# A decoder layer on one core: the next batch's self-attention stacks issued by ScalarE

## Chip, core and metric

One core of a Trainium2 chip runs the whole program. The metric is the device time of one execution in microseconds; lower is better. 

## What is computed

The reference is one pre-norm decoder layer over 8 sequences of 100 tokens, width 512, 16 heads of 32:

```python
x = x + attn(layernorm(x), ...)            # rope, decay, softmax, head norm, gate
x = x + xattn(layernorm(x), ctx, ctx, ...) # 722 context rows for each sequence
x = x + ffn(layernorm(x), ...)             # 8 experts, best by reconstruction, adapter
```

Of these, the part that the change touches is the self-attention's scores: for each head, `Q K^T / sqrt(32)` plus a decay term, softmax, times V. The products Q and K (after rope) of all batches are computed at the start and stored to DRAM as two f16 planes (a high part and a rest). Before a batch's scores are computed, they are brought back as stacks: three planes' worth of 32 rows one above the other, so that one product over 96 rows gives the sum of three partial products.

## The kernel before

Five engines (TensorE PE, ScalarE ACT, VectorE DVE, GpSimd POOL and the sync engine SP, which issues the DMAs) each follow a list of steps written out by hand: `FIRST`, then `ORDER` once for each of five periods, then `LAST`. A step is a task, a number and a batch, as `sexp3` of batch 4. `AHEAD` says for which batch a task in a period works: the self-attention tasks run two batches ahead, keys and values one ahead, the cross-attention in the current one. Engines meet only through semaphores; each engine takes its list strictly in order. `ready_of(task, arg, n)` is the count of `pj_ready` at which TensorE's product of that step is done.

The names that matter:

- `ss0` to `ss2` (SP): the self-attention stacks of the next batch. `self_stack(n, g)` at L565 waits for the stores of Q and K and issues two DMAs (L569) for the block g of 32 rows, one into `q1` and one into `k1`; each moves 100 KB in rows of 100 f16 values. Before it, SP waits at L682 for the last scores of batch n, as these read the same tiles.
- `sscore0` to `sscore3` (PE, L1517): scores of four heads each; `sscore0` waits for both stacks. VectorE adds the decay (L1189, whose products `sbias` GpSimd makes at L734) and takes the maxima (`smax`, L1197); ScalarE takes the exponentials (`sexp`, L904, four instructions for a step); `strans` turns them (PE L1523, ACT L910, DVE L1200) and `sout` multiplies by V.
- `c` (ACT L862, POOL L720): the context of a batch split in two planes. `k` (PE L67, ACT L870, DVE L1133) and `v` (PE L67, ACT L881, DVE L1139): cross-attention keys and values, first half of the result by ScalarE, the rest by VectorE, which needs ScalarE's part and then frees the PSUM bank.
- `M` (PE L1470): scores of one head against 722 context rows into the one PSUM buffer `MX`; VectorE takes their maximum (L1146) and only then may TensorE write the next `M`. `X` (DVE L1154) and `W` spread the maxima. `S` (PE L1486, ACT L896 and L899, POOL L725): transposed scores and their exponentials. `O` (PE L1498, L1500; DVE L1162): times V.
- `sgate` (DVE L1244) multiplies the normed output by the gate; `nproj` (PE L67, ACT L938, DVE L1269) is the cross-attention query; `kst` (SP L562, waits at L634) and `qs` (SP L641) stack keys and queries for `M`.

In a period the lists run, around the change:

```python
"PE":  ... k3 M5 strans0 k4 O0 S1 M6 k5 M7 k6 M8 S2 strans1 O1 W1 M9 ...
"ACT": ... k3 strans0 c4 sexp3 c5 k4 S1 k5 k6 S2 strans1 sturn W1 ...
"DVE": ... snew smax3 M5 k3 strans0 M6 k4 sgate M7 k5 X1 M8 k6 M9 ...
"POOL": c0 sbias0 sbias1 sbias2 c1 sbias3 c2 c3 S0 snew S1 c4 S2 ...
"SP":  c0 c1 smean c2 c3 ss0 ss1 kst0 kst1 c4 ss2 kst2 qs0 c5 ...
```

In `FIRST` the order differs. `sexp3` of batch 0 is followed on ScalarE by `strans0`, `strans1`, that of batch 1 by `H7`, `v2`, `nturn`, that of batch 2 by `nproj` of batch 1. On TensorE, `sscore0` of batch 1 comes right after `strans3` of batch 0, and `sscore0` of batch 2 right after `strans3` of batch 1.

The five PSUM banks of the projections are given out in turn; a product waits until the bank's last reader (mostly VectorE) is done.

Of the kernel before, what the change touches and what calls it, by code (L numbers as in the profile page):

```python
# [30 lines left out]
B, T, E = 8, 100, 512  # L31
H, HD = 16, 32
# [5 lines left out]
HALF = B // 2  # L38
# [12 lines left out]
QPLANES = (0, 0, 1)  # L51
KPLANES = (0, 1, 0)
# [175 lines left out]
NG = H // GROUP  # L228
# [20 lines left out]
QK = [(w, j, hf) for hf in range(2) for w in range(2) for j in range(2)]  # L249
# [95 lines left out]
def program(nc, d, keep):  # L345

    with ExitStack() as ctx:
# [29 lines left out]
        q1 = view(own, 0, (P, H, P), F16)  # L377
        k1 = view(own, 4096, (P, H, P), F16)
# [93 lines left out]
        a_qout, a_vout, a_gst = ([sem(f"{n}_stored{i}") for i in range(2)] for n in ("qk", "v1", "gate"))  # L472
# [65 lines left out]
        def piece(i):  # L538
# [7 lines left out]
                return d["w"]["dec"][:, 2 * j:2 * j + 2], flat.rearrange("p (n e) -> p n e", n=2), dec[:, :, 2 * j:2 * j + 2]  # L546
            return d["w"]["base"][:, 2 * j:2 * j + 2], flat.rearrange("p (c e) -> p c e", c=2), base[:, :, 2 * j:2 * j + 2]

        @block.sync
        def _(sp):  # L550

# [8 lines left out]
            def key_stack(pair, g):  # L560
                for r in range(HPC):
                    sp.dma_start(kst[HD * g:HD * (g + 1), 2 * HPC * pair + r:2 * HPC * (pair + 1):HPC, 0:S],  # L562
                                 keys[HD * r:HD * (r + 1), 2 * pair:2 * pair + 2, KPLANES[g], :]).then_inc(s_kst[pair], 16)

            def self_stack(n, g):  # L565
                for i in range(2):
                    sp.wait_ge(a_qout[i], 16 * len(QK) // (2 if n < HALF else 1))
                for stack, src, planes, s in ((q1, d["q1"], QPLANES, s_self[0]), (k1, d["k1"], KPLANES, s_self[1])):
                    sp.dma_start(stack[HD * g:HD * (g + 1), :, 0:T],  # L569
                                 src[planes[g], :, bass.ds(n * T, T)].rearrange("(h w) t -> w h t", w=HD)).then_inc(s, 16)  # L570

            def self_values(n):
                tiles_stored(sp, a_vout, n)
# [9 lines left out]
            for task, arg, n in STEPS["SP"]:  # L583
                if task == "gx":
                    sp.dma_start(xa[:, 2 * arg:2 * arg + 2], d["xt"][:, 2 * arg:2 * arg + 2]).then_inc(a_x[arg], 16)
                elif task == "gl":
                    after(sp, a_wlo, arg - NSTA + 1)
                    sp.dma_start(astage[:, arg % NSTA], half(arg)[0]).then_inc(a_w[arg % NSTA], 16)
                elif task == "gc":
                    context(0)  # L590
                    context(1)
                elif task == "Hs":
                    w, j, hf = QK[arg]
                    sp.wait_ge(a_qlo, arg + 1)
                    for pl_ in range(2):
                        sp.dma_start((d["q1"], d["k1"])[w][pl_, 2 * P * j:2 * P * (j + 1), hf * NT:(hf + 1) * NT]
                                     .rearrange("(p a) t -> p a t", a=2), qhl[:, arg % 2, pl_]).then_inc(a_qout[arg % 2], 16)
                elif task == "Vo":
                    sp.wait_ge(a_vlo, arg + 1)
                    m = ROWS_OF[arg]  # L600
                    sp.dma_start(d["v1"][P * arg:P * arg + m], vbuf[0:m, arg % 2].rearrange("t h w -> t (h w)")
                                 ).then_inc(a_vout[arg % 2], 16)
                elif task == "Go":
                    sp.wait_ge(a_gout, arg + 1)
                    m = ROWS_OF[arg]
                    sp.dma_start(d["gate"][P * arg:P * arg + m], gout[0:m, arg % 2]).then_inc(a_gst[arg % 2], 16)
                elif task == "go":

                    sp.wait_ge(s_initd, 4)
                    for g in range(3):  # L610
                        self_stack(0, g)
                    self_values(0)
                elif task == "gg":

                    sp.wait_ge(a_dv, 6)
                    self_gate(0)
                elif task == "gr":
                    for name, r in (("bv", 4), ("gamma", 1), ("beta", 2), ("bo", 3)):
                        sp.dma_start(rows[name][:, :], d["rows"][r:r + 1, :].broadcast_to((T, E))).then_inc(s_const, 16)
                elif (task, arg) == ("late", 1):  # L620
                    for i in range(2):
                        sp.wait_ge(a_vout[i], 16 * ((NTILE + 1 - i) // 2))
                        sp.wait_ge(a_qout[i], 16 * len(QK))
                    for name, r in (("xbv", 5), ("xbo", 6)):
                        sp.dma_start(rows[name][:, :], d["rows"][r:r + 1, :].broadcast_to((T, E))).then_inc(s_xrows, 16)
                elif task == "c":
                    context(NCX * n + arg + 2)
                elif task == "kst":
                    pair = arg // 3
                    if n == 0:  # L630
                        sp.wait_ge(s_init, 2)
                    sp.wait_ge(s_klo, NKU * n + C * (pair + 1))
                    if n >= 1:
                        sp.wait_ge(st_ready, ST_AT["S", H // 2 * (pair + 1) - 1, n - 1] + 2)  # L634
                    key_stack(pair, arg % 3)
                elif task == "qs":
                    if n == 0:
                        sp.wait_ge(s_init, 4)
                    sp.wait_ge(s_q2lo, C * (n + 1))
                    for g in range(3):  # L640
                        sp.dma_start(qst[HD * g:HD * (g + 1), n % 2, arg:H:HPC, 0:T],  # L641
                                     q2[HD * arg:HD * (arg + 1), QPLANES[g], :, :]).then_inc(s_qst[arg], 16)
                elif task == "smean":
                    after(sp, s_x2out, 16 * (n - 2))
                    self_x(n)
                elif task == "tproj":
                    if n < XC:
                        sp.wait_ge(s_x2, n + 1)
                        sp.dma_start(d["x2"][n], x1[:, n % 3]).then_inc(s_x2out, 16)
                elif task == "xl":  # L650
                    sp.wait_ge(pj_ready, context_read(B - 2))
                    sp.wait_ge(s_x2out, 16 * (n + 1))
                    sp.dma_start(xc[:, n], d["x2"][n]).then_inc(s_xc[n], 16)
                elif task == "l":
                    if arg < STAGES:
                        sp.wait_ge(s_sout, NG * B)
                    else:
                        sp.wait_ge(s_wlo, arg - STAGES + 1)
                    sp.dma_start(piece(arg)[1], piece(arg)[0]).then_inc(s_l[arg % STAGES], 16)
                    if arg == len(PIECES) - 1:  # L660
                        sp.wait_ge(st_ready, ST_AT["S", H - 1, B - 2] + 2)
                        sp.dma_start(conn[:, :], d["connected"]).then_inc(s_cin, 16)
                        sp.dma_start(iota[:, :], d["iota"]).then_inc(s_cin, 16)
                elif task == "ad":
                    k = n % NAD
                    sp.wait_ge(s_sel, n // HALF + 1)
                    if n < NAD:

                        sp.wait_ge(pv_done, H * B)
                    else:  # L670
                        sp.wait_ge(s_adlo, 2 * (n - NAD + 1))
                        sp.wait_ge(s_mid, 2 * (n - NAD) + 1)
                    a = sp.value_load(sel[0:1, n:n + 1], min_val=0, max_val=NA - 1)
                    for dst, src in ((wd32[k], d["w"]["down"]), (wu32[k], d["w"]["up"])):
                        sp.dma_start(dst, src[a]).then_inc(s_ad[k], 16)
                elif task == "up":
                    sp.wait_ge(s_res, n + 1)
                    sp.dma_start(d["out"][n], x_of(n)).then_inc(s_out, 16)
                elif n + 1 >= B:
                    continue  # L680
                elif task == "ss":
                    sp.wait_ge(pj_ready, ready_of("sscore", NG - 1, n))  # L682
                    self_stack(n + 1, arg)
                elif (task, arg) == ("sout", NG - 1):
                    sp.wait_ge(s_sout, NG * (n + 1))
                    self_values(n + 1)
                elif task == "sgate":
                    sp.wait_ge(s_vec, vec(n, "gated"))
                    self_gate(n + 1)
# [100 lines left out]
        def _(act):  # L790
# [8 lines left out]
            for task, arg, n in STEPS["ACT"]:  # L799
# [101 lines left out]
                elif task == "sexp":  # L901
                    act.wait_ge(s_smax, NG * n + arg + 1)
                    for h in range(GROUP * arg, GROUP * (arg + 1)):
                        ins = act.activation(sc[:, h], sc[:, h], ACT.Exp, bias=mx1[:, h:h + 1])  # L904
                    ins.then_inc(s_sexp, 1)
                elif task == "strans":
                    act.wait_ge(pj_ready, ready_of(task, arg, n))

# [781 lines left out]
```

## Time and profile before

| | us |
|---|---|
| median of 3 runs | 715.68 |
| lowest, highest | 712.3, 716.83 |
| the profiled execution | 716.1 |
| its span in the profile | 714.3 |
| PE busy | 660.7 |
| VectorE busy | 540.3 |
| ScalarE busy | 486.6 |
| GpSimd busy | 441.4 |
| granted TensorE clock, mean | 0.993 |

Busy time is the sum of an engine's instructions; issuing of DMAs and waiting on semaphores are not in it. In a timeline row the first number is the start in us from the span's start, the second the duration, then the engine (a q behind the name is the engine's instruction queue, which issues DMAs), the line of the kernel, the operation and its tiles, and in brackets the engine's idle time before it and what ended that. Consecutive instructions of one line are merged, with their count.

### The profile page before, as it was taken

Reading aid. Unit: us, or ns where it says so; the run is one execution under the profiler, and the core shown is the slowest. Engines: PE = TensorE matmul, PEld = TensorE weight load, DVE = VectorE, ACT = ScalarE, POOL = GpSimd, SP = SyncE. Lnnn points to the kernel's source line nnn. Section 1 sums busy time; section 2 is a strip of 40 time slices with the busy share of each in tenths; the row PEclk is TensorE's granted clock in tenths of the full one; section 3 lists DMA queues with packets and bytes.
Section 4 is the critical chain, followed back from the end, with each engine's and each line's share of the span. In section 5 each row is a group of like instructions: output and inputs, shape, how many; then the busy total and the mean of one; then the engine's idle time right before and its main releaser. Section 6 shows DMA issues by size and latency. Waiting matters only on the chain.

```text
span 714.3 us, 17718 instructions
## 1 busy us (share of the span) xinstructions
PE 660.7 (92%) x6421; PEld 413.7 (58%) x6421; DVE 540.3 (76%) x1033; ACT 486.6 (68%) x1236; POOL 441.4 (62%) x488
## 2 busy tenths in 40 slices
PE   1799999999999999999999999999999989879897
PEld 1454555657656766666666676666556656545443
DVE  5898967888479749758956973994697688688864
ACT  4645666458857767776775777677376889885733
POOL 1143529437756686685677667668464669978840
PEclk9999999999999999999999999999999989999999
DMA  8678647560563354045245415404523331200213
GB/s 222 201 218 194 173 134 200 133 149 13 116 144 73 74 120 116 14 105 157 36 89 136 86 43 121 124 1 96 152 88 72 75 99 32 89 1 1 61 30 123
DMA packets 82291, 73.43 MB, mean 103 GB/s; under 512 B 45405, under 2 KB 71261, under 8 KB 82206
## 3 DMA queue, kind: packets, MB, share of 16 engines
q1 hardware_dynamic: 81444, 71.87, 39.3%
q8 instruction: 52, 0.85, 0.5%
q10 hardware_dynamic: 762, 0.44, 0.3%
q14 instruction: 33, 0.27, 0.1%
HBM read 42.83 MB, written 9.24 MB: 73 GB/s over the span
## 4 chain that ended last, share of the span: by engine, by line
PE 60%; DVE 21%; POOL 7%; issue 6%; DMA 3%; ACT 2%; SPq 1%; DVEq 0%; POOLq 0%; ACTq 0%
PE b_ps L67 44%; DVE b_mx L1146 5%; PE b_ps L1470 4%; PE b_ps L1486 3%; PE b_ps L1498 3%; POOL b_late L725 2%; DMA b_self<-in_xt 2%; DVE b_late L1052 1%; DVE b_keys L1133 1%; PE b_ps L1546 1%; DVE k_xWq L1069 1%; PE b_ps L1500 1%; POOL k_ch L781 1%; POOL b_keys L770 1%; PE b_ps L1523 1%
## 5 line engine op out<-in xcount | busy, mean ns | idle before, releaser
L725 POOL TENSOR_TENSOR b_late<-b_late 128x300 f16<-128x300 f32 x256 | 199.7, 804 | 97.0 <-ACT b_late L899 96.5
L1146 DVE TENSOR_REDUCE b_mx<-b_ps 100x1 f32<-100x722 f32 x128 | 115.4, 902 | 27.4 <-PE b_ps L1470 26.3
L67 PE MATMUL b_ps<-k_xWkv,k_ch 128*128 128x512 f16 (+1 forms) x576 | 132.0, 379 | 0.0
L67 PE MATMUL b_ps<-k_ch,k_xWkv 128*128 128x361 f16 x768 | 129.9, 319 | 1.1 <-DVE k_xWkv L1052 1.0
L896 ACT ACTIVATE b_late<-b_ps 128x300 f32<-128x300 f32 x256 | 109.9, 429 | 23.8 <-PE b_ps L1486 22.8
L899 ACT ACTIVATE b_late<-b_ps 128x300 f16<-128x300 f32 x256 | 112.2, 438 | 1.9 <-PE b_ps L1498 1.2
L720 POOL TENSOR_TENSOR k_ch<-b_cst,k_ch 128x361 f16<-128x361 f32 x64 | 59.5, 930 | 81.7 <-ACT k_ch L862 81.7
L67 PEld LDWEIGHTS b_ps<-k_ch,k_xWkv 128*128 128x128 f16 x768 | 73.4, 98 | 42.9 <-DVE b_keys L1133 1.5
L67 PEld LDWEIGHTS b_ps<-k_xWkv,k_ch 128*128 128x128 f16 (+1 forms) x576 | 56.2, 101 | 56.9 <-issue 0.4
L67 PE MATMUL b_ps<-b_late 128*128 128x400 f16 (+2 forms) x360 | 73.8, 361 | 1.5 <-DVE b_late L1047 1.3
L1470 PE MATMUL b_ps<-b_late 96*128 96x361 f16 x256 | 61.9, 323 | 11.6 <-DVE b_mx L1146 10.0
L870 ACT ACTIVATE b_keys<-b_ps,cols 128x361 f16<-128x361 f32 x64 | 35.9, 560 | 45.2 <-PE b_ps L67 44.6
L1486 PE MATMUL b_ps<-b_late 128*128 128x100 f16 x768 | 56.1, 209 | 1.8 <-ACT b_late L887 1.1
L67 PEld LDWEIGHTS b_ps<-b_late 128*128 128x128 f16 (+1 forms) x360 | 34.6, 99 | 35.3 <-issue 6.0
L1486 PEld LDWEIGHTS b_ps<-b_late 128*128 128x128 f16 x768 | 43.0, 98 | 12.7 <-DVE b_self L1200 1.6
L734 POOL TENSOR_TENSOR b_self<-pd,ld 100x400 f32<-100x400 f32 x32 | 31.0, 975 | 22.8 <-DVE b_self L1189 13.4
L904 ACT ACTIVATE b_self<-b_self,b_mx 100x100 f32<-100x100 f32 x128 | 37.0, 366 | 7.6 <-DVE b_mx L1197 7.6
L994 ACT ACTIVATE b_v<-b_v 128x400 f32<-128x400 f32 x64 | 33.2, 534 | 13.1 <-DVE b_v L1322 11.6
L67 PE MATMUL b_ps<-b_keys,k_xWkv 128*128 128x400 f16 x192 | 37.7, 332 | 4.2 <-POOL b_keys L770 3.2
L1133 DVE SCALAR_TENSOR_TENSOR b_keys<-b_ps,cols,b_keys 128x361 f16<-128x361 f32 x64 | 37.4, 584 | 4.3 <-ACT b_keys L870 4.3
L862 ACT ACTIVATE k_ch<-b_cst 128x361 f16<-128x361 f32 x64 | 32.2, 505 | 7.3 <-PE b_ps L67 4.9
L1470 PEld LDWEIGHTS b_ps<-b_late 96*128 96x128 f16 x256 | 20.8, 99 | 25.8 <-issue 9.1
(254 smaller groups left out, 1427.2 us busy)
## 6 DMA issues: line engine op xcount, KB each, us to landing
b_late<-b_keys SPq DMA_DIRECT2D x192, 90.2 KB, 2.2
b_cst<-in_ctx SPq DMA_DIRECT2D x64, 180.5 KB, 3.1
b_self<-q SPq DMA_DIRECT2D x24, 100.0 KB, 3.4
b_self<-k SPq DMA_DIRECT2D x24, 100.0 KB, 3.8
b_late<-b_q SPq DMA_DIRECT2D x96, 25.0 KB, 1.9
b_self<-in_w_enc SPq DMA_DIRECT2D x4, 512.0 KB, 4.1
b_self<-in_w_dec SPq DMA_DIRECT2D x4, 512.0 KB, 3.7
b_self<-v SPq DMA_DIRECT2D x8, 203.1 KB
```

The costliest lines, as they stand in the source:

```text
L67: mm = pe.matmul(out, stationary(a, c), moving(b, c), start=(start and i == 0), stop=(stop and i == len(steps) - 1))
L720: pool.tensor_tensor(dst[:, 1], cst[:, hf], dst[:, 0], ALU.subtract).then_inc(s_clo, 1)
L725: pool.tensor_tensor(pl[:, arg % 2, half, 0:T], p32[:, (2 * H * n + 2 * arg + t) % 3], ph[:, arg % 2, half, 0:T], ALU.subtract).then_inc(s ...
L870: act.activation(keys[:, oc, 0, hf * SH:(hf + 1) * SH], ps[:, bank_of(task, arg, n), 0:SH], ACT.Identity, bias=cols[:, 3 * C + oc:3 * C + ...
L896: act.activation(p32[:, (2 * H * n + 2 * arg + t) % 3], src, ACT.Exp, scale=SC).then_inc(s_p32, 1)
L899: act.activation(ph[:, arg % 2, t * KT // 2:(t + 1) * KT // 2, 0:T], src, ACT.Exp, scale=SC).then_inc(st_free, 1)
L904: ins = act.activation(sc[:, h], sc[:, h], ACT.Exp, bias=mx1[:, h:h + 1])
L994: act.activation(sq2[:, arg % C], err[:, i % 2], ACT.Square, scale=1.0 / WS).then_inc(s_sq, 1)
L1133: dve.scalar_tensor_tensor(out=keys[:, oc, 1, cut], in0=ps[:, bank_of(task, arg, n), 0:SH], scalar=cols[:, 3 * C + oc:3 * C + oc + 1], in1 ...
L1146: dve.tensor_reduce(mx[:, arg:arg + 1], ps[0:T, MX:MX + 2, 0:SH], AX.XY, ALU.max).then_inc(mx_done, 1)
L1470: mm = pe.matmul(ps[:, MX + hf, 0:SH], qst[0:96, n % 2, arg, :], kst[0:96, arg, hf * SH:(hf + 1) * SH], start=True, stop=True)
L1486: mm = pe.matmul(ps[:, bank, k * T:(k + 1) * T], kst[:, arg, kt * P:(kt + 1) * P], qst[:, n % 2, arg, 0:T], start=True, stop=True)
```

## The change

The function `self_stack` takes the issuing engine as its first argument and moves out of the sync engine's block. Batch 0's stacks are still issued by SP, in the step `go`. Those of batches 1 to 7 are no longer issued by SP in `ss0`, `ss1`, `ss2`; those steps stay in the lists and do nothing. ScalarE issues all six DMAs of them, one after the other, right behind the four exponentials of `sexp3` of the batch before, with the same waits. The lists of all engines are as they were.

```diff
+        def self_stack(eng, n, g):
+
+            for i in range(2):
+                eng.wait_ge(a_qout[i], 16 * len(QK) // (2 if n < HALF else 1))
+            for stack, src, planes, s in ((q1, d["q1"], QPLANES, s_self[0]), (k1, d["k1"], KPLANES, s_self[1])):
+                eng.dma_start(stack[HD * g:HD * (g + 1), :, 0:T],
+                              src[planes[g], :, bass.ds(n * T, T)].rearrange("(h w) t -> w h t", w=HD)).then_inc(s, 16)
+
@@ in the sync engine's block
-            def self_stack(n, g):
-                for i in range(2):
-                    sp.wait_ge(a_qout[i], 16 * len(QK) // (2 if n < HALF else 1))
-                for stack, src, planes, s in ((q1, d["q1"], QPLANES, s_self[0]), (k1, d["k1"], KPLANES, s_self[1])):
-                    sp.dma_start(stack[HD * g:HD * (g + 1), :, 0:T],
-                                 src[planes[g], :, bass.ds(n * T, T)].rearrange("(h w) t -> w h t", w=HD)).then_inc(s, 16)
@@ step go
                     for g in range(3):
-                        self_stack(0, g)
+                        self_stack(sp, 0, g)
@@ step ss
-                elif task == "ss":
-                    sp.wait_ge(pj_ready, ready_of("sscore", NG - 1, n))
-                    self_stack(n + 1, arg)
@@ ScalarE, step sexp
                     ins.then_inc(s_sexp, 1)
+                    if arg == NG - 1 and n + 1 < B:
+
+                        act.wait_ge(pj_ready, ready_of("sscore", NG - 1, n))
+                        for g in range(3):
+                            self_stack(act, n + 1, g)
```

## Rows read from the trace of the kernel before

**Rows 1.** The page: the span, and the chain that ended last by engine.
```profile
span 714.3 us, 17718 instructions
PE 60%; DVE 21%; POOL 7%; issue 6%; DMA 3%; ACT 2%; SPq 1%; DVEq 0%; POOLq 0%; ACTq 0%
```

**Rows 2.** Waits of the sync queue: waited for, us in total, times, longest.
```profile
SPq L634 <- PE b_ps L1486: 122.1, 9, 22.2
```

**Rows 3.** The stacks' issues at L569: ns min/median/max; then landing times.
```profile
L569 SPq DMA_DIRECT2D b_self<-q x24: 317/382/780, 63.8 to 429.4; - x24
L569 SPq DMA_DIRECT2D b_self<-k x24: 480/488/1517, 64.2 to 429.8; - x24
...
DMA to landing us min/median/max: 2.5/3.7/5.3
```

**Rows 4.** Timeline of TensorE, then the chain (start, us, what), batch 3's first scores.
```profile
204.44 0.69 PE L1517 MATMUL b_ps<-b_self 96*128 96x100 f16 x12 [0.66 <-DMA b_self<-k]
...
204.89 2.08 POOL b_self L734 x2
```

**Rows 5.** Timeline of ScalarE's queue: first and last of its seven issues.
```profile
0.75 0.39 ACTq L792 DMA_DIRECT2D ident<-in_ident  x1
...
3.77 0.42 ACTq L795 DMA_DIRECT2D pd<-in_pos_diff  x1
```

**Rows 6.** Timeline of ScalarE: `sexp3` of batch 4, then `k4`.
```profile
281.97 1.18 ACT L904 ACTIVATE b_self<-b_self,b_mx 100x100 f32<-100x100 f32 x4 [0.95 <-DVE b_mx L1197]
...
283.45 0.54 ACT L870 ACTIVATE b_keys<-b_ps,cols 128x361 f16<-128x361 f32 x1
```

**Rows 7.** Timeline of VectorE there: a product, `k4`, `sgate`, the maximum of `M7`.
```profile
280.76 0.69 DVE L1239 TENSOR_TENSOR b_og<-b_og,b_small 100x512 f32<-100x512 f32 x1
...
284.47 0.59 DVE L1133 SCALAR_TENSOR_TENSOR b_keys<-b_ps,cols,b_keys 128x361 f16<-128x361 f32 x1
284.97 1.01 DVE L1244 SCALAR_TENSOR_TENSOR b_og<-b_og,b_gate 100x512 f32<-100x512 f32 x1
285.90 0.90 DVE L1146 TENSOR_REDUCE b_mx<-b_ps 100x1 f32<-100x722 f32 x1
```

**Rows 8.** The chain in that stretch: `M8`.
```profile
287.49 0.31 PE b_ps L1470 x2
```

**Rows 9.** Timelines in batch 3's stretch: ScalarE, VectorE twice, GpSimd, TensorE (`M8`).
```profile
221.67 0.55 ACT L870 ACTIVATE b_keys<-b_ps,cols 128x361 f16<-128x361 f32 x1
...
223.38 2.67 DVE L1244 SCALAR_TENSOR_TENSOR b_og<-b_og,b_gate 100x512 f32<-100x512 f32 x1
225.97 0.90 DVE L1146 TENSOR_REDUCE b_mx<-b_ps 100x1 f32<-100x722 f32 x1
...
224.03 1.47 POOL L725 TENSOR_TENSOR b_late<-b_late 128x300 f16<-128x300 f32 x2
...
227.02 0.47 PE L1470 MATMUL b_ps<-b_late 96*128 96x361 f16 x2 [0.99 <-DVE b_mx L1146]
```

**Rows 10.** Batch 1: timeline of ScalarE (`sexp3`); the chain (`sscore0` of batch 2).
```profile
127.69 1.17 ACT L904 ACTIVATE b_self<-b_self,b_mx 100x100 f32<-100x100 f32 x4
...
132.56 0.18 PE b_ps L1517 x4
```

**Rows 11.** Timelines behind `sexp3` of batch 2: ScalarE, VectorE (`nproj`); the chain.
```profile
179.49 1.05 ACT L938 ACTIVATE b_q<-b_ps,cols 128x100 f16<-128x100 f32 x4
...
180.57 1.01 DVE L1269 SCALAR_TENSOR_TENSOR b_q<-b_ps,cols,b_q 128x100 f16<-128x100 f32 x4 [0.52 <-ACT b_q L938]
...
182.63 0.43 DVE b_late L1162
```

**Rows 12.** Batch 0: timeline of ScalarE (`sexp3`); the chain (V products, `sscore0`).
```profile
82.84 1.18 ACT L904 ACTIVATE b_self<-b_self,b_mx 100x100 f32<-100x100 f32 x4 [1.23 <-DVE b_mx L1197]
...
84.58 5.18 PE b_ps L67 x24
...
90.77 0.18 PE b_ps L1517 x4
```

## The prediction

> **What bounds the kernel now.** I read the page first. The chain that ended last lies on TensorE for 60% and on VectorE for 21%; DMA holds 3%, ScalarE 2% and the sync queue 1% [rows 1]. So neither the queue that loses work nor the engine that gains it sets the end today. What counts is how soon a later ScalarE hands its delay to one of the two engines that do. The second view is the sync queue's own waits: 122.1 us of nine waits at L634, the key stack's wait, the longest 22.2 us [rows 2]. What the sync queue saves per batch mostly falls into that wait. Then I read each place where the new issues land: the four exponentials of `sexp3` and the rows that follow them on ScalarE, VectorE and TensorE, seven places in all (batches 0 to 6).
>
> **What is removed.** Each of seven batches takes six issues off the sync queue; with batch 0's own six, which stay, they are 24 of q and 24 of k, median 382 and 488 ns [rows 3]. Three of each are 2.6 us, some 2.9 with the gaps. Most of these 20 us is worth nothing, because it ends in the wait of [rows 2]. One place could pay. At 204.44 TensorE waited 0.66 us for the k stack of batch 3, the only such wait; now that stack is begun some 20 us sooner. But the chain passes that stretch through GpSimd's two `sbias` products, 204.89 to 206.97, on which VectorE's next step waits [rows 4]. So I count 0 for it, and 0.7 as the bound on the gain.
>
> **What is added.** After `sexp3`, ScalarE meets waits that are already true (the scores of group 3 fed the very maxima that `sexp3` used, and batch 0's stacks have passed the first condition on the stores) and then six issues. ScalarE's own only issues in the trace are the seven at the start, 0.75 to 4.19, so 0.49 us each [rows 5], and six are 2.95 us. The sync engine's medians agree, and I take D = 2.95 us per batch, 21 us in all. The lower bound is an issue that begins while the four exponentials still run: they last 1.18 us [rows 6], so D could be as small as 1.8. The upper bound is six issues that each wait for one of sync's. The slowest stack issue was 1.52 us, 1.0 above its median [rows 3]; half of that on each issue is 3 us more, so D up to 6 where both queues issue.
>
> The Trainium skill ("Perfetto Trace Analysis", section on the HWDGE DMA instruction) says that the descriptor generator is shared by the issuing sequencers and locked for exclusive use, and that the sequencer is free only once descriptors are made. By that rule ScalarE pays all of D and more when sync is issuing. The start of this trace, where both queues issue, shows ScalarE at 0.49 us each [rows 5], so little lock time there.
>
> **Where D goes, place by place.** Behind `sexp3` in batches 3 to 6 stand `c5`, `k4`, `S1`, `k5`. `c5` only feeds GpSimd much later. `k4` matters. ScalarE's half of `k4` ran 283.45 to 283.99 [rows 6]; with D it ends at 286.94, and VectorE's half, which waits for it, starts at 286.98 in place of 284.47 [rows 7]: 2.5 us late. Behind it on VectorE are `sgate` and the maximum of `M7`, and TensorE may not write `M8` before that maximum is read. `sgate` took 1.01 us here, partly beside GpSimd; a product of the same shape took 0.69 just before [rows 7], and with `S1` late GpSimd should be idle, so I take 0.69. Then `M7`'s maximum starts at 288.1 instead of 285.90 and lasts 0.9, and 0.15 later (the gap in [rows 9]) `M8` starts, at 289.15. The chain has it at 287.49 [rows 8]. **Cost: 1.65 us** in batch 4, and batch 5 shows the same pattern 60 us later.
>
> Batches 3 and 6 are kinder. There `sgate` took 2.67 us, 223.38 to 226.05, beside GpSimd's back-to-back work, and `M8` waited 0.99 us for the maximum begun at 225.97 [rows 9]. `k4` on ScalarE ends at 222.22, so 225.17 with D; VectorE's half runs to 225.7, `sgate` then takes 0.69 beside an idle GpSimd, and the maximum starts at 226.4. **Cost: 0.4 us each.** If it meets `S1`'s two subtractions (1.47 us) instead, 1.9.
>
> Batch 1 is the worst. The exponentials end at 128.86, the last k issue starts at 131.3, and with a landing of 3.7 us (2.5 to 5.3 [rows 3]) it is there at 135.0. The chain has TensorE at `sscore0` of batch 2 at 132.56 [rows 10]. **Cost: 2.5 us** (1.3 to 4.1 by the landing). `v2` on ScalarE comes D late too, and so does the next use of its bank; both delays lie in the same stretch of TensorE, and only the later one counts.
>
> Batch 2: ScalarE's `nproj` at 179.49 goes to 182.44, VectorE's four steps from 180.57 to 183.52; VectorE had some 0.6 us free before 182.63, where the chain enters it [rows 11]. **Cost: 2.35 us.**
>
> Batch 0: the exponentials end at 84.02, so the copies of the transposes come 2.7 us late, but two V products of 5.18 us on TensorE cover them. The last k issue starts at 86.5 and lands at 90.2 (89.0 to 91.8); the chain has `sscore0` at 90.77 [rows 12]. Between 0 and 1.0 I take 0.3. **Cost: 0.3 us.**
>
> Sum: 0.3 + 2.5 + 2.35 + 2 x 0.4 + 2 x 1.65 = 9.25 us. The profiled run was 716.1 us (span 714.3 [rows 1], 1.8 us around it), 0.4 above the median of 715.68: 716.1 + 9.25 - 0.4 = 724.95, so **725 us**.
>
> **Rivals.**
> 1. *The issue overlaps the exponentials* (D = 1.8). Every cost falls by 1.15 or to nothing: batch 1 costs 1.3, batch 2 1.2, batches 4 and 5 0.5 each, batch 0 nothing, and batches 3 and 6 gain 0.7 each because `sgate` slips into an idle GpSimd: sum 2.1, 718 us, which a measurement of this kernel (1%) can't tell from no change. For it: the issues wait for nothing that the exponentials do. Against it: no row shows ScalarE issuing under its own work.
> 2. *ScalarE waits for the descriptor generator or ports clash*. In batches 1 and 2 the sync queue issues all through the stretch. With D = 6 there, 3 us more in each, 725 + 6 = 731 us. The start rows [rows 5] speak against it. It is what the Trainium skill's lock rule above would give.
> 3. *Not slower*: the delayed ScalarE costs nothing, as `k4` reaches VectorE in time, and the clash at `sgate` goes. It decides if D is under 0.5 us. Then `M8`'s wait of 0.99 [rows 9] is gained in batches 3 and 6, and at most 0.7 at 204 us [rows 4]: 713 us. For it only that ScalarE sits on 2% of the chain; against it [rows 6] and [rows 7], where VectorE takes `k4` 0.5 us after ScalarE has it.
> 4. *No effect at all*: the change does what it says, but shifts sit in slack that I took for none: 716 us.
>
> **How the numbers follow.** Forecast 0.56, rival 1 0.22, rival 2 0.12, rival 3 0.06, rival 4 0.04. The forecast's own spread is 722 to 729: batch 1 can give back 1.2 or cost 1.6 more, batch 0 0.7 more, `sgate` 1.5 more in each of two. The range to hold 8 in 10 goes from 717 to 731; it leaves out rivals 3 and 4 and half of 2. The bound of 1% is 722.8 us. Slower by over 1%: rival 2 and nine tenths of the forecast, 0.62. Within 1%: the rest of the forecast, rivals 1 and 4, and half of rival 3, 0.35. Faster by over 1%: what is left of rival 3, 0.03, as it would need more than its own price.
>
> **What would show it.** In the profile after: six issue rows on the scalar queue between the last exponential and the next ScalarE step, 2.9 us from first to end; idle time on VectorE before `k4` of some 2 us; TensorE idle before `M8` by some 1.6 us in batches 4 and 5 and little more than now in 3 and 6; a wait for the q or k stack at batch 2's `sscore0` of 2 to 3 us; sync's waits at L634 longer by about what it no longer issues. I am wrong if the issues overlap the exponentials, if `sgate` keeps its 1.0 to 2.7 us, or if the stacks land much sooner than 3.7 us on a queue of their own.

## The result and the profile after

The changed kernel takes **730.4 us** (median of 6 runs, 724.63 to 731.54) against 715.19 for the kernel before (6 runs in the same session, 712.3 to 716.83): a ratio of 1.0194, 95% interval 1.0161 to 1.0227. The profiled execution took 730.95 us, 14.85 more than the 716.1 of before. Four of the six executions lie between 729.85 and 731.54 us with a mean granted clock of 0.983 to 0.986; the other two took 724.63 and 725.12 us at 0.991 and 0.988, so what follows takes apart one of the four.

The page of the changed kernel: the span, and the chain that ended last by engine and by line.

```profile
span 729.2 us, 17718 instructions
...
PE 54%; DVE 22%; issue 7%; POOL 7%; DMA 4%; ACTq 3%; ACT 2%; SPq 1%; DVEq 0%; POOLq 0%
PE b_ps L67 40%; DVE b_mx L1149 5%; PE b_ps L1473 4%; PE b_ps L1489 3%; ACTq L554 3%; POOL b_late L723 3%; PE b_ps L1501 2%; DMA b_self<-in_xt 2%; DVE k_xWq L1072 2%; DVE b_late L1055 1%; DMA b_self<-k 1%; POOL k_ch L779 1%; PE b_ps L1549 1%; PE b_ps L1503 1%; DVE b_keys L1136 1%
```

Against [rows 1], TensorE's share of the chain fell from 60% to 54%, and two new members stand in it: ScalarE's queue at the stack issues (L554), 3%, and a transfer of a k stack, 1%.

The stacks' issues at L554, who waited for them, and their landing; then the sync queue's longest waits (columns as in [rows 2] and [rows 3]).

```profile
L554 ACTq DMA_DIRECT2D b_self<-q x21: 309/444/2332, 83.7 to 420.6; - x21
L554 ACTq DMA_DIRECT2D b_self<-k x21: 509/512/1597, 84.1 to 421.1; - x21
...
  PE b_ps L1520: 3.5, 2
...
DMA to landing us min/median/max: 2.5/3.8/7.3
```

```profile
SPq L635 <- PE b_ps L1489: 138.1, 13, 23.2
```

An issue costs ScalarE's queue about what it cost sync's [rows 3]: medians of 0.44 and 0.51 us against 0.38 and 0.49, and two over 0.8 us, 2.33 and 1.60. TensorE now waits for a stack twice, 3.5 us in all. Sync's wait grew from 122.1 [rows 2] to 138.1 us: what sync no longer issues, it waits.

Timeline of ScalarE in batch 4, where [rows 6] showed `k4` one step behind the exponentials. Below it the last issues of batch 0, then of batch 2.

```profile
296.00 0.38 ACT L902 ACTIVATE b_self<-b_self,b_mx 100x100 f32<-100x100 f32 x1 [0.95 <-DVE b_mx L1200]
296.08 0.31 ACTq L554 DMA_DIRECT2D b_self<-q  x1
...
296.55 0.63 ACT L902 ACTIVATE b_self<-b_self,b_mx 100x100 f32<-100x100 f32 x2
...
298.58 0.51 ACTq L554 DMA_DIRECT2D b_self<-k  x1
299.14 0.50 ACT L860 ACTIVATE k_ch<-b_cst 128x361 f16<-128x361 f32 x1 [1.96 <-issue]
299.55 0.55 ACT L868 ACTIVATE b_keys<-b_ps,cols 128x361 f16<-128x361 f32 x1
```

```profile
85.86 2.33 ACTq L554 DMA_DIRECT2D b_self<-q  x1
88.22 0.62 ACTq L554 DMA_DIRECT2D b_self<-k  x1
88.89 0.90 ACT L913 ACTIVATE b_self<-b_ps 100x400 f16<-100x400 f32 x2 [4.06 <-issue]
...
190.75 1.60 ACTq L554 DMA_DIRECT2D b_self<-k  x1
192.54 0.58 ACT L941 ACTIVATE b_q<-b_ps,cols 128x100 f16<-128x100 f32 x2 [2.68 <-issue]
```

The first issue begins 0.08 us after the first exponential, not behind the last: two of the six run under the exponentials, and a third begins there (at 297.03; the last exponential ends at 297.18). So the engine itself is idle for 1.96 us in batches 4 to 6, 2.24 in batch 3, 2.38 in batch 1, and 2.68 and 4.06 where one issue was long.

What follows on VectorE: `v2`, `nproj`, then batch 4 as in [rows 7].

```profile
136.63 0.69 DVE L1142 TENSOR_TENSOR b_v<-b_ps,b_v 128x512 f16<-128x512 f32 x1 [1.93 <-ACT b_v L879]
...
193.62 1.01 DVE L1272 SCALAR_TENSOR_TENSOR b_q<-b_ps,cols,b_q 128x100 f16<-128x100 f32 x4 [3.17 <-ACT b_q L941]
...
300.13 0.60 DVE L1136 SCALAR_TENSOR_TENSOR b_keys<-b_ps,cols,b_keys 128x361 f16<-128x361 f32 x1 [1.55 <-ACT b_keys L868]
300.64 0.68 DVE L1247 SCALAR_TENSOR_TENSOR b_og<-b_og,b_gate 100x512 f32<-100x512 f32 x1
```

And on TensorE: the five kinds of new idle time.

```profile
92.92 0.34 PE L1520 MATMUL b_ps<-b_self 96*128 96x100 f16 x4 [1.34 <-DMA b_self<-k]
...
137.38 0.29 PE L1526 MATMUL b_ps<-ident,b_self 100*100 100x100 f32 x1 [1.20 <-DVE b_v L1142]
...
140.04 0.49 PE L1520 MATMUL b_ps<-b_self 96*128 96x100 f16 x4 [2.12 <-DMA b_self<-k]
...
194.69 0.72 PE L1489 MATMUL b_ps<-b_late 128*128 128x100 f16 x6 [1.38 <-DVE b_q L1272]
...
302.28 0.47 PE L1473 MATMUL b_ps<-b_late 96*128 96x361 f16 x2 [0.77 <-DVE b_mx L1149]
```

In batch 3 the wait at `M8` is nearly that of [rows 9], 1.05 us against 0.99. A smaller one is new, at `M6`:

```profile
235.33 0.48 PE L1473 MATMUL b_ps<-b_late 96*128 96x361 f16 x2 [0.28 <-DVE b_mx L1149]
...
241.06 0.47 PE L1473 MATMUL b_ps<-b_late 96*128 96x361 f16 x2 [1.05 <-DVE b_mx L1149]
```

`M6` of batch 3 waits for a maximum that VectorE began at 234.37, before ScalarE's first issue of that batch (234.58). So that batch's issues didn't cause it. Ahead of that maximum two small VectorE steps took 0.74 and 0.68 us (231.59, 232.36) in place of 0.17 each.

All these waits together don't add up to 14.9 us. The rest is in the granted clock. Three stretches of the changed kernel, then the same work in the kernel before (columns: us from the start, length, busy time and instructions of PE, PEld, DVE, ACT and POOL, TensorE's granted clock as a share of full, DMA share, GB/s).

```profile
92.90:96.50 3.60, 3.58 (x26) 1.76 (x27) 3.14 (x9) 1.00 (x2) 0.85 (x1) 0.75 0.17 64
138.00:147.00 9.00, 6.96 (x68) 5.99 (x69) 3.28 (x10) 2.20 (x7) 3.71 (x4) 0.62 0.63 152
194.00:206.00 12.00, 10.10 (x118) 7.12 (x119) 5.94 (x15) 9.29 (x28) 8.39 (x12) 0.72 0.59 114
```

```profile
85.00:96.00 11.00, 11.00 (x95) 6.05 (x93) 8.60 (x20) 4.88 (x9) 0.85 (x1) 1.00 0.44 140
134.00:146.00 12.00, 12.00 (x93) 7.00 (x91) 9.73 (x22) 3.29 (x9) 3.50 (x4) 1.00 0.45 111
182.00:206.00 24.00, 21.65 (x285) 14.64 (x283) 11.95 (x24) 16.02 (x42) 18.60 (x24) 1.00 0.63 139
```

Before, TensorE had its full 2.4 GHz in all three places. After, each group of stalls is followed by a stretch at 1.2 GHz: by the trace's clock record 94.7 to 98.1, 139.1 to 145.9 and 197.1 to 204.0. Both kernels have two more such stretches late: 519.8 to 523.2 and 574.4 to 581.2 before, 535.0 to 538.4 and 593.1 to 596.5 after. The second is 3.4 us longer before, and the changed kernel gets part of its loss back there. The second of each, before and then after:

```profile
574.40:581.20 6.80, 5.50 (x53) 4.18 (x54) 5.58 (x10) 5.65 (x16) 3.38 (x4) 0.50 0.28 88
...
593.10:596.50 3.40, 3.40 (x33) 2.28 (x30) 2.64 (x5) 3.20 (x10) 2.34 (x3) 0.50 0.02 5
```

How far the same TensorE instruction is shifted between the two traces splits the loss (start before, start after, difference, all us; read from the two timelines):

```
 79.05   79.86    0.81   offset from the start of the program
 90.66   92.96    2.31   batch 0, the stall on the k stack
 94.10   98.04    3.94   1.2 GHz
132.03  137.38    5.34   batch 1, v2 late
132.40  140.04    7.64   batch 1, the stall on the k stack
136.58  146.98   10.41   1.2 GHz
182.75  194.69   11.94   batch 2, nproj late
189.36  203.95   14.59   1.2 GHz
216.59  229.94   13.34   given back
221.54  235.33   13.78   M6 of batch 3
227.02  241.06   14.04   M8 of batch 3
287.32  302.28   14.96   M8 of batch 4
347.63  363.52   15.89   M8 of batch 5
398.11  413.65   15.55   given back
403.32  419.31   15.99   M6 of batch 6
408.79  424.77   15.98   M8 of batch 6
575.70  591.57   15.87   late; only the kernel before is at 1.2 GHz here
577.80  592.95   15.14   end of that work
710.09  724.94   14.86   end
```

Stalls: 1.5 + 1.35 + 2.3 + 1.5 in batches 0 to 2, less 1.25 given back by 230 us; 0.93 each at `M8` of batches 4 and 5; 0.70 and 0.43 net in batches 3 and 6, which come from `M6` and the product behind it (0.63 each), as `M8` itself adds 0.07 and -0.20; less 0.34 given back ahead of batch 6. That is 8.1 us with rounding. (Where the table doesn't show what stood just ahead of a row, it was 3.99 at 132.03, 13.97 at `M8` of batch 3 and 16.18 at that of batch 6.) Work at 1.2 GHz: 1.6 + 2.8 + 2.65 = 7.05 us. With the offset of 0.8 that makes the 16.0 at 425 us. Behind it 1.1 go back. Of these, 0.7 lie between 575.7 and 577.8, where the kernel before has its clock at 1.2 GHz and the changed one doesn't yet. So the clock's net share is rather 6 us than 7, and the end stands at 14.9.

### The profile page after: what moved, and what is told of

The parts are those of the page before. It is cut to its first block, busy times and chain, and to the rows that moved or that the text cites. A ratio compares the mean times of both kernels' runs of the same rounds, so it can differ in the third digit from the quotient of the medians.

```text
span 729.2 us, 17718 instructions
## 1 busy us (share of the span) xinstructions
PE 668.8 (92%) x6421; PEld 417.4 (57%) x6421; DVE 536.9 (74%) x1033; ACT 485.7 (67%) x1236; POOL 440.6 (60%) x488
## 4 chain that ended last, share of the span: by engine, by line
PE 54%; DVE 22%; issue 7%; POOL 7%; DMA 4%; ACTq 3%; ACT 2%; SPq 1%; DVEq 0%; POOLq 0%
PE b_ps L67 40%; DVE b_mx L1149 5%; PE b_ps L1473 4%; PE b_ps L1489 3%; ACTq L554 3%; POOL b_late L723 3%; PE b_ps L1501 2%; DMA b_self<-in_xt 2%; DVE k_xWq L1072 2%; DVE b_late L1055 1%; DMA b_self<-k 1%; POOL k_ch L779 1%; PE b_ps L1549 1%; PE b_ps L1503 1%; DVE b_keys L1136 1%
## 5 line engine op out<-in xcount | busy, mean ns | idle before, releaser
L67 PE MATMUL b_ps<-k_ch,k_xWkv 128*128 128x361 f16 x768 | 131.5, 322 | 1.1 <-DVE k_xWkv L1055 1.0
L67 PE MATMUL b_ps<-b_late 128*128 128x400 f16 (+2 forms) x360 | 76.3, 370 | 1.5 <-DVE b_late L1050 1.3
```

The source lines that it names most:

```text
L67: mm = pe.matmul(out, stationary(a, c), moving(b, c), start=(start and i == 0), stop=(stop and i == len(steps) - 1))
```

## Experiments

Theory A: what ScalarE's late steps and the later stacks hold up on TensorE, and the clock that falls behind it. Theory B: in the runs that split the batches, an equal cost in each of the seven places; in `only2`, contention of the moved transfers alone. The kernel before ran beside all of these: 715.8 us in the median, single executions from 712.8 to 720.7. The trace of a run is that of one of its executions, not always a typical one.

**Which batches pay.** ScalarE issues the stacks in some batches only, sync in the others as before.

```diff
-                    if arg == NG - 1 and n + 1 < B:
+                    if arg == NG - 1 and n + 1 < B and n < 3:     # only3to6: n >= 3
+                elif task == "ss" and n >= 3:                     # only3to6: n < 3
+                    sp.wait_ge(pj_ready, ready_of("sscore", NG - 1, n))
+                    self_stack(sp, n + 1, arg)
```

> ScalarE issues the stacks only behind sexp3 of batches 0, 1 and 2; those behind batches 3 to 6 go back to the sync engine. Theory A (short stalls of TensorE behind ScalarE and behind the late stacks in batches 0 to 2, each followed by a stretch at half the granted clock, make most of the loss): by the step by step shift of TensorE between the two traces, batches 3 to 6 add 2.6 us of the 15, so this kernel keeps 12 to 13 us over the kernel before, 727 to 728 us, with three half-clock stretches before 210 us. Theory B (every one of the seven places costs about the same, by ScalarE's held time): 3/7 of 15.2 us, 721.7 us.

> The other half: ScalarE issues only behind sexp3 of batches 3 to 6, the sync engine the rest. Theory A: 2.6 to 3.5 us over the kernel before, 718 to 719 us, and no half-clock stretch between 30 and 500 us. Theory B: 4/7 of 15.2, 8.7 us, 724 us.

Measured: 726.79 us for batches 0 to 2 (1.0130, 1.0089 to 1.0171) and 718.93 for 3 to 6 (1.0037, 1.0009 to 1.0065): 11.0 and 3.1, together 14.1 of the 15. Both fit A and exclude B. Batches 0 to 2 repeat the three stretches at 1.2 GHz (95.9, 140.3 and 198.3 us); with 3 to 6 alone none appears in the trace before 577.0 us, although TensorE waits 0.78 us at `M8` in batches 4 and 5. But that trace is of an execution of 714.41 us, the fastest of ten. The four up to 715.92 us had a mean granted clock of 0.995 to 0.998, the six from 718.91 us on 0.989 to 0.992, so slow stretches may hold much of the 3.1 us of the median, and no trace shows where.

`only0to2` also sets a better mark for batches 3 and 6 than the kernel before does. There sync issues, `M6` waits 0.29 us in both batches as in the changed kernel (0.28), and `M8` then waits for nothing where it waited 0.99: TensorE gains 0.95 us in each. Beside this, the issues of the changed kernel cost 1.2 us in batch 3 and 0.95 in batch 6. Then one batch at a time:

> ScalarE issues the stacks behind sexp3 of batch 0 alone, the sync engine all the others. Theory A: a stall of 1.0 to 1.6 us at sscore0 of batch 1 for the stack, then one half-clock stretch of some 3.4 us that costs 1.6: 3 us over the kernel before, 718.5 us. Theory B: 15.2/7, 2.2 us without a clock step.

> Behind batch 1 alone. Theory A: 3 to 4 us of stalls (a bank, then the stack), one half-clock stretch of some 6.8 us that costs 2.7 to 3.4: 6.4 us over the kernel before, 721.5 us. Theory B: 2.2 us, 717.5 us.

> ScalarE issues the stacks in batch 2 only. Theory A with the clock: a TensorE stall of 1.4 on VectorE's q step, a stretch of some 7 us at 1.2 GHz behind it (2.2 us), 1.1 given back by 230 us: 718.0 to 719.0, and only0 + only1 + only2 add to about what only0to2 cost (11.0 us), within 2 us. Theory B (contention of transfers, nothing from ScalarE's occupation): within 0.7 of before.

Measured: 720.27 (one run), 721.69 (one run), and 717.47 (1.0019, 0.9989 to 1.0048), so 4.5, 5.9 and 1.7 us, 12.1 against the 11.0 of all three. A single execution of the kernel before has come out anywhere from 712.8 to 720.7 us, so for `only0` and `only1` the traces count, not the times. `only1` on TensorE:

```profile
133.34 0.55 PE L1529 MATMUL b_ps<-ident,b_self 100*100 100x100 f32 x4 [1.22 <-DVE b_v L1145]
136.01 0.34 PE L1523 MATMUL b_ps<-b_self 96*128 96x100 f16 x4 [2.12 <-DMA b_self<-k]
```

The same two stalls as in the changed kernel, so they need no issues in other batches. The time of `only2` lies below what I expected of theory A by half a microsecond, and its interval includes no change at all, so it doesn't decide between A and B; its trace has the wait on VectorE that A expects, 1.84 us, and a stretch at 1.2 GHz of 10.2 us (184.9 to 195.2) where I expected 1.4 and some 7.

**Issues that move no stack.** Sync issues the stacks as before; ScalarE issues six transfers of the same shape, the same rows of Q and K, into spare DRAM that nothing reads.

```diff
+                        for g in range(3):
+                            for k, src, planes in ((0, d["q1"], QPLANES), (1, d["k1"], KPLANES)):
+                                act.dma_start(d["spare"][n, k, HD * g:HD * (g + 1)], src[planes[g], :, bass.ds((n + 1) * T, T)]
+                                              .rearrange("(h w) t -> w h t", w=HD)).then_inc(s_dummy, 16)
```

> The sync engine issues all stacks as in the kernel before, and ScalarE issues six transfers of the same shape and source behind each sexp3 into a spare DRAM tensor that nobody reads: ScalarE's held time alone, the stacks in time. Theory A: nothing in batch 0, where V products cover it, 1.2 to 1.8 us in batch 1 (the bank behind v2), 1.8 in batch 2, 3 in batches 3 to 6, and one or two of the three half-clock stretches, 2.3 to 2.7 us each: 7 to 12 us more than before, 722 to 727 us. Rival C (the late landing of the stacks is what costs, ScalarE's time is hidden): 715 to 717 us.

Measured: 734.68 us (1.0271, 1.0248 to 1.0293), 19 us over before and above every forecast. The issues of `occupy`, and ScalarE in its batch 4:

```profile
L915 ACTq DMA_DIRECT2D spare<-q x21: 527/584/1587, 82.9 to 420.7; - x21
L915 ACTq DMA_DIRECT2D spare<-k x21: 649/667/2137, 83.6 to 421.3; - x21
```

```profile
295.04 1.38 ACTq L915 DMA_DIRECT2D spare<-k  x1
296.47 0.50 ACT L865 ACTIVATE k_ch<-b_cst 128x361 f16<-128x361 f32 x1 [3.61 <-issue]
```

These issues, which write to DRAM, are longer (median 0.58 and 0.67 in place of 0.44 and 0.51), and ScalarE is idle for 3.1 to 5.5 us in place of 2.0 to 4.1. TensorE's waits at `M8` in batches 3 to 6 grew with it, to 1.87, 2.42, 2.15 and 2.11 us; a stretch at 1.2 GHz followed that of batch 4 (300.7) and that of batch 6 (427.0), and none the other two. No wait for a stack is over 0.3 us. So no stack needs to be late for a loss, but this run has more transfers and longer issues in one, and does not part occupation from contention. The next does.

**ScalarE held back without any DMA.** The kernel before, with four unread copies of 100x400 behind the exponentials of batch 1.

```diff
+                    if arg == NG - 1 and n == 1:
+                        act.wait_ge(pj_ready, ready_of("sout", 1, n))
+                        act.wait_ge(s_sexp, NG * (n + 1))
+                        for i in range(4):
+                            act.activation(sph[:, 1, :, 0:T], sc[:, 0:GROUP], ACT.Copy).then_inc(s_spare, 1)
+                            act.wait_ge(s_spare, i + 1)
```

> No transfer is moved: the sync engine issues all stacks as in before. In batch 1 alone ScalarE, behind its last exponentials, waits for the sout of group 1 and then makes four copies of 100x400 that nothing reads, which keeps it from its next step for about 2.4 us, as the six issues do (2.40 in only1). Theory A (what counts is for how long ScalarE's steps are held back, by whatever): the stall of TensorE on VectorE's v step is 1.2 us as in only1, the stall of 2.12 on the stack is missing, the time 717.0 to 718.5, between before (715.8) and only1 (721.69). Rival H (the cost is of the issues and the moved transfers, not of ScalarE held back): no stall on the v step, 715.5 to 716.3.

Measured: 718.3 us (1.0045, 1.0026 to 1.0065), +2.5. ScalarE, then TensorE:

```profile
129.74 2.25 ACT L911 ACTIVATE b_self<-b_self 100x400 f16<-100x400 f32 x4 [0.84 <-PE b_ps L1540]
132.01 0.87 ACT L829 ACTIVATE b_late<-b_qrot 128x800 f16<-128x800 f32 x1
```

```profile
134.16 0.55 PE L1530 MATMUL b_ps<-ident,b_self 100*100 100x100 f32 x4 [1.93 <-DVE b_v L1146]
```

The copies and their waits held ScalarE for 3.1 us (128.90 to 132.01), 0.7 more than the issues, and TensorE's wait for VectorE's `v2` is 1.93, 0.7 more than in `only1`. One for one: for this stall it counts how long ScalarE is away, and no DMA is needed. The wait for the stack is missing. Here no slow stretch follows at once; one of 3.4 us comes at 188.6. The trace is of the fastest of ten executions (715.43 us), so it shows the stall but doesn't account for the 2.5 us of the median.

**The long issue of batch 0.** In the changed kernel sync issues the 512 KB load of half a weight matrix 0.2 us before ScalarE's first issue. The order of `only0` with that load one step later:

```diff
-        Go1.0 Go2.0 Hs4.0 gg0.0 ss0.0 ss1.0 ss2.0 Go3.0 gl13.0 Vo2.0 Vo3.0 c2.1
+        Go1.0 Go2.0 Hs4.0 gg0.0 ss0.0 ss1.0 ss2.0 Go3.0 Vo2.0 gl13.0 Vo3.0 c2.1
```

> ScalarE issues the stacks in batch 0 only, as in only0 (720.27 us in one run; a ScalarE issue of 2.30 us, ScalarE idle 3.99, a TensorE stall of 1.44 on the stack and a stretch at 1.2 GHz behind it); and the sync engine issues the 512 KB load of a weight half not 0.2 us before ScalarE's first issue but behind the next value store, some 8 us later. Theory F (the long issue and the late landing in batch 0 come from that load, which fills the DMA engines just as the stacks' descriptors are issued): no issue over 0.7 us, ScalarE idle 2.0 behind them, the stacks land in about 4 us, no stall on the stack, no stretch at 1.2 GHz, 715.5 to 717.0. Rival G (the long issue is of ScalarE's queue itself, the fifth of a burst, whatever else runs): the issue of 2.3 and the stall of 1.4 stay, 719.5 to 720.5.

Measured: 716.24 us (1.0004, 0.9986 to 1.0021): of the 4.5 us of `only0` (one execution) 0.4 are left, within the interval. Its fifth and sixth issue on ScalarE's queue and what follows, then the load on sync's, then the clock.

```profile
85.23 0.44 ACTq L554 DMA_DIRECT2D b_self<-q  x1
85.70 0.51 ACTq L554 DMA_DIRECT2D b_self<-k  x1
86.26 0.90 ACT L916 ACTIVATE b_self<-b_ps 100x400 f16<-100x400 f32 x2 [2.06 <-issue]
```

```profile
89.72 0.43 SPq L589 DMA_DIRECT2D b_late<-in_w_wo  x1
```

```profile
83.00:98.00 15.00, 15.00 (x131) 8.58 (x129) 10.53 (x22) 8.51 (x16) 0.85 (x1) 1.00 0.64 142
```

So the 2.3 us issue is a 0.44 us issue made long by the load beside it. What it waits for isn't shown. Busy DMA engines alone don't do it: in batch 4 of the changed kernel the last issue took its usual 0.51 us while the DMA share was 1.01 (298.5 to 299.1). ScalarE is still idle for 2.06 us, and it costs nothing here, as the prediction had it for the copies of batch 0. The same move in the changed kernel:

> The changed kernel (ScalarE issues all stacks of batches 1 to 7) with the one move of late13: the 512 KB load of a weight half goes out behind the next value store. Theory: of the shift in the changed kernel, batch 0's part goes (the stall of 1.34 on the stack and the stretch at 1.2 GHz behind it, together 2.9, and the issue of 2.33), the parts of batches 1 to 6 stay, and the time falls from 730.4 by 3 to 4, to 726.0 to 727.5. Rival: a stretch at 1.2 GHz taken away early comes back at another place, as with the unread products (730.23), and the time stays at 729 to 731.

Measured: 726.72 us (1.0131, 1.0078 to 1.0183), 3.7 below the changed kernel, with four executions and an interval that overlaps that of the changed kernel. The trace is clearer than the time: the wait for the stack and the stretch at 94.7 us are gone, the later ones stay (137.7 and 192.3).

**TensorE kept busy through the stall.** The changed kernel, with 6 and 9 unread products of 128x512 ahead of the stack wait in batches 0 and 1.

```diff
                     if arg == 0:
+                        for _ in range({1: 6, 2: 9}.get(n, 0)):
+                            pe.matmul(ps[:, bank, :], wb["xWk"][:, 0, 0, 0:P], wb["xWk"][:, 0, 1, :], start=True, stop=True)
```

> The changed kernel, with products that nobody reads ahead of the wait for the stacks on TensorE: 6 of 128x512 in sscore0 of batch 1, 9 in sscore0 of batch 2, about as long as the stalls of 1.34 and 2.12 us there. They do not shorten the wait. Theory A: the clock keeps its upper level behind the one in batch 1, perhaps behind that in batch 2 (1.2 us of idle stay just before it), so 1.6 to 4.3 us less than the changed kernel, 726 to 729 us. If the half-clock stretches have another cause than the idle time: 730 to 732 us.

Measured: 730.23 us (1.0188, 1.0162 to 1.0213), no gain in time. Windows of `warm` behind the two filled stalls and around its batch 6, then two rows of that batch:

```profile
90.00:98.00 8.00, 7.96 (x70) 4.28 (x69) 6.09 (x14) 4.12 (x8) 0.85 (x1) 1.00 0.37 101
134.00:147.00 13.00, 11.15 (x112) 7.01 (x113) 8.04 (x18) 4.86 (x12) 6.44 (x6) 1.00 0.65 138
...
421.00:429.00 8.00, 6.91 (x68) 5.04 (x69) 6.58 (x13) 5.66 (x15) 5.03 (x7) 0.79 0.00 0
```

```profile
416.42 1.93 ACTq L554 DMA_DIRECT2D b_self<-q  x1
```

```profile
422.09 0.47 PE L1473 MATMUL b_ps<-b_late 96*128 96x361 f16 x2 [2.27 <-DVE b_mx L1149]
```

The expected gain is there and is lost again. The stall of batch 0 is filled; in batch 1 the products fill 2.1 us, and waits of 1.19 us ahead of them and 1.01 us behind them remain. The clock stays at 2.4 GHz in both places, and the instruction that starts at 203.95 in the changed kernel starts at 199.16: 4.8 us sooner, 0.8 of them already there at 60 us. Then one issue in batch 4 took 1.38 us and one in batch 6 1.93 (0.45 and 0.44 in the changed kernel); TensorE waited 0.87 and 1.5 us longer, and slow stretches at 423.5 and 652.2 us came that the changed kernel has not. No other queue issued a transfer in the 4 us ahead of either, so a load from another queue isn't the only thing that makes an issue long; what did it here stays open.

**Two other orders.** `sp_early`: the kernel before, with only `ss2` of batch 2 moved forward on sync, right behind `ss1`. `spread`: sync issues block 0, ScalarE one block behind `sexp2` and one behind `sexp3` (in batches 0 and 2 both behind `sexp3`).

```diff
+                elif (task, arg) == ("ss", 0):
+                    sp.wait_ge(pj_ready, ready_of("sscore", NG - 1, n))
+                    self_stack(sp, n + 1, 0)
-                        for g in range(3):
+                    for g in {NG - 1: (1, 2) if n in (0, 2) else (2,), NG - 2: () if n in (0, 2) else (1,)}.get(arg, ()):
```

> The kernel before with one step moved: the sync engine issues the third pair of batch 3's stacks (ss2 of batch 2) right behind the second, ahead of three kst and qs steps. It takes away TensorE's wait of 0.66 us at 204 us. By theory A, whose shift shows 1.1 us given back there in the changed kernel: 0.5 to 1.1 us faster than the kernel before, 714 to 715 us. As I wrote ahead of the result (the chain passes elsewhere): no difference.

> The sync engine issues the first pair at its old place, ScalarE one pair behind sexp2 and one behind sexp3 (for batches 0 and 2 both behind sexp3). In the trace of the changed kernel the first pair of issues runs under the exponentials (0.09 us after the first begins) and the idle time behind six is 2.0 us. So one pair leaves ScalarE idle 0 to 0.1 us and two pairs some 0.8. Theory A: no stall long enough for a clock step, batches 3 to 6 cost nothing, batch 1 less than 0.5, batch 2 about 0.8, and up to 1.1 us are given back at 204 us: 714 to 717 us. If each issue cost ScalarE its full length: 4 to 5 us over the kernel before.

Measured: 715.91 (0.9999, 0.9976 to 1.0022) and 715.36 (0.9988, 0.9962 to 1.0014). The wait of [rows 4] goes in `sp_early`, and the next `M` waits 0.93 us for VectorE in place of 0.12: the chain does pass elsewhere. ScalarE in batch 4 of `spread`:

```profile
282.60 0.52 ACTq L554 DMA_DIRECT2D b_self<-k  x1
282.72 0.63 ACT L905 ACTIVATE b_self<-b_self,b_mx 100x100 f32<-100x100 f32 x2
283.26 0.49 ACT L863 ACTIVATE k_ch<-b_cst 128x361 f16<-128x361 f32 x1
```

Two issues end under the exponentials, and ScalarE goes on without a gap. In batch 5 an issue of 0.94 us held it for 0.23 us, and the price was larger: `sgate` took 3.21 us on VectorE in place of 1.01, and `M8` waited 1.66 us. That is as far as this idea goes: no version measured is faster than the kernel before.

## Why the prediction was right in sign and short in size

Forecast 725.0 us with a range of 717 to 731; measured 730.4. Slower by over 1% was the likeliest case and came. **The step that failed is the sum**, which priced what TensorE waits for and took the work behind each wait at its old speed. It had no term for TensorE's clock, and that term measured 7.05 us by 204 us, some 6 net of what the kernel before loses later. That the stalls' sum came out near the forecast is partly luck, as its terms miss in both directions. So is it that 730.4 still lies in the range: the upper end, 731, is the time of rival 2, whose 3 us more in batches 1 and 2 did not come.

| | forecast | stalls | 1.2 GHz |
|---|---|---|---|
| batch 0 | 0.3 | 1.5 | 1.6 |
| batch 1 | 2.5 | 3.65 | 2.8 |
| batch 2 | 2.35 | 1.5 | 2.65 |
| batches 3 and 6, `M8` | 0.8 | -0.1 | |
| batches 3 and 6, `M6` | 0 | 1.25 | |
| batches 4 and 5 | 3.3 | 1.9 | |
| given back by 230 us and ahead of batch 6 | 0 | -1.6 | |
| sum | 9.25 | 8.1 | 7.05 |

- **D = 2.95.** Wrong in its mechanism: rival 1's overlap took place, the first issue 0.08 us after the first exponential. Idle time was 1.96 us, close to that rival's 1.8, but its 718 us didn't follow. The Trainium skill ("Advanced Engine Details and Errata", section "Sequencer and Instruction Queues") says that the sequencer pushes an engine instruction into a queue, where it waits for its semaphore and resources, and reads the next; the trace agrees, with issues that start under the exponentials ahead of them in the list.
- **The waits for sync's issues (rival 2).** Not as priced. Its place was batches 1 and 2 with D = 6: measured 2.38 and 2.68 there. In batch 1 sync issued seven transfers in the same stretch, and ScalarE's issues took 0.52 to 0.61 us in place of 0.44 and 0.51. In batch 2 ScalarE's last issue took 1.60 us (190.75 to 192.35) just beside one of sync's that took 1.34 (190.95 to 192.29). That is this rival's kind of wait, but one issue in six and 0.7 us of idle time. The longest came in batch 0, where `late13` shows the weight load as its cause. The Trainium skill's section on the HWDGE DMA instruction ("Perfetto Trace Analysis") says that DMA engines may start before all descriptors are made, above all when more are made than the buffer holds. An issue that waits for room there would fit 2.33 us beside the 512 KB load and 0.44 without it; that it waits for this is argued, not shown.
- **Batches 4 and 5** (1.65 each). The path was right link by link: `k4` late, `sgate` at 0.68 us as taken (0.69), `M7`'s maximum, `M8`. With 1.0 us less of D it cost 0.93. VectorE's idle time before `k4` was 1.55 us, forecast some 2.
- **Batches 3 and 6** (0.4 each, at `M8`): 0.07 and -0.20 at `M8`, with `sgate` at 0.68 in both and D at 2.24 and 1.96. A loss of 0.63 each came at `M6`, where I had priced none; `only0to2` has the same wait there with sync issuing, so it isn't a price of these batches' issues.
- **Batch 1** (2.5). The last k issue began at 134.54 and TensorE went on at 140.04, 5.5 us later and not 3.7, beside sync's key stacks. The stack is what counts, as I had let it: with the `v2` wait of 1.20 ahead of it TensorE still stood 2.12 us more. Together 3.65 us, 1.1 over the forecast: some 1.8 more for the landing, less 0.75 by which the overlap began the last issue earlier.
- **Batch 2** (2.35): 1.5, with D at 2.68; where the other 0.6 went isn't shown. **Batch 0** (0.3): 1.5, all from the collision with the weight load.
- **The gain** (0): 1.25 us were given back by 230 us, more than my bound of 0.7, and half of it was lost again at `M6`. A TensorE that comes later finds small waits on other engines shorter (0.47 us at 216.33 before, none after); `sp_early`, which moves the stack alone, gains nothing.

The clock term is shown by two runs. With the stalls filled by unread products the clock stays up, and the shift at 204 us falls by 4.0 us of the 4.4 that the two stretches had cost. With the weight load moved both stall and stretch of batch 0 go. The Trainium skill ("TensorE: Matmul & The Clock Gate", section on oscillation) tells of a product loop that waits for its DMA: the wait drops the clock, and the next work starts slow. The trace agrees in kind. Here waits of 1.3 to 3.3 us in batches 0 to 2 had that price, and waits of 0.8 us in batches 4 and 5 had none. But in `occupy` waits of 1.87 and 2.15 us had none either. Why `actwork1` paid only much later after a wait of 1.93 stays open, and with it any rule for when the price falls due.

## What to carry to other kernels

In these traces issues on ScalarE's queue run under its own earlier instructions: as many as fit there are free (two under four exponentials), and the rest hold the engine's next steps. When a change puts new waits on a TensorE that runs at full clock, price the work behind the wait too; here that nearly doubled the loss. Ask what else is issued in that microsecond: one 512 KB load started 0.2 us ahead cost some 3 us by the trace (a stall of 1.5 and 1.6 at 1.2 GHz). And before a shift is put down to a step, look whether it begins before that step does: `M6` of batch 3 was late before any issue of its batch.

## What was unexpected of the hardware

- The same transfer shape took 0.44 and 0.51 us to issue into SBUF and, in `occupy`, 0.58 and 0.67 us into DRAM.
- An issue took 2.33 us in place of 0.44 when 512 KB had been started just before on the other queue, and one took 1.93 with nothing issued on another queue in the 4 us before.
- A slow stretch removed at one place can be followed by new ones hundreds of microseconds later: the time of the filled version is within 0.2 us of the changed kernel's, while at 204 us it was 4.8 ahead.
